# Gated cross-attention and mixture of experts: attention in pairs of batches with row-tiled scores, 13th hidden tile merged

## The edit

The attention goes by pairs of batches. Each batch is two half steps of eight heads; the stack holds heads 0 to 7 in array rows 0 to 63 and heads 8 to 15 in rows 64 to 127, so that a score matmul has 48 (or 51) rows of a 64-row tile, and each pair of matmuls writes two banks. A mask matmul also has 64 rows: there are two for each bank, the second with the halves swapped by a DMA. Row maxima and exponentials take two banks at once. The values of two heads share one 32-row block of PSUM. GpSimd does both normalisations and the last cut of queries and keys. Every loop is written out. The routing of the first four and the next four batches is worked out before the attention ends, that of the last eight after it. In the 13th tile both first-layer products of its 48 rows come from one group of three matmuls.

```diff
-        for n in range(G):                       # scores(b, g), four times a batch
-            pe.matmul(o[:, n * P:(n + 1) * P], stack[0:C_ROW, place(b), 0, G * g + n, :],
-                      stack[0:C_ROW, place(b), 1, G * g + n, :], start=n == 0, stop=False, ...)
-        pe.matmul(o[:, :]..., ident_bf[:], mask_add[:, place(b), 0:P]...broadcast_to([P, G, P]),
-                  start=False, stop=True, ...).then_inc(s_score, 1)
+        for n in range(G):                       # scores(b, h), twice a batch
+            for g in range(2):
+                pe.matmul(score_banks[:, g, n * P:(n + 1) * P], side(b, g, QROWS, 0, G * h + n),
+                          side(b, g, QROWS, 1, G * h + n), start=n == 0, stop=False, ...)
+        add_mask(score_banks, b, 0).then_inc(s_score, 1)
+    def add_mask(o, b, way):
+        for k, held in ((0, mask_add), (1, mask_swap)):
+            for g in range(2):
+                rows_g = slice(64 * g, 64 * g + 64)
+                m = held[rows_g, b // 2 % STACK_RING, b % 2, way * P:(way + 1) * P]
+                mm = pe.matmul(o[:, g, :]..., ident_bf[rows_g, k, :], m...broadcast_to([64, G, P]),
+                               start=False, stop=k == 1, ...)
+        return mm
+    def side(b, g, rows_n, w, i):
+        return stack[64 * g:64 * g + rows_n, b // 2 % STACK_RING, w, i, b % 2 * P:b % 2 * P + P]
-        dve.tensor_reduce(neg_max[:, place(b, 2), G * g:G * g + G], score_bank[g % 2]..., AX.X, ALU.max, ...)
+        dve.tensor_reduce(neg_max[:, b % 2, :, G * h:G * h + G], score_banks[:, :, :]..., AX.X, ALU.max, ...)
-        act_e.activation(probs[:, g, :], prob_bank[g % 2][:, :], ACT.Exp)
+        act_e.activation(probs[:, n % PROB_RING], prob_banks[:, :, :], ACT.Exp, scale=QSCALE)
-            mm = pe.matmul(value_bank[32 * n:32 * n + 32, g * P:(g + 1) * P], v_one[:, place(b), G * g + n, :],
-                           probs[:, g, n * P:(n + 1) * P], start=True, stop=True)
+                    at = 256 * g + 32 * (G * h + n)
+                    mm = pe.matmul(value_bank[32 * n:32 * n + 32, h * P:(h + 1) * P],
+                                   v_one[:, b // 2 % STACK_RING, b % 2, at:at + 32],
+                                   probs[:, (2 * b + h) % PROB_RING, g, n * P:(n + 1) * P],
+                                   start=g == 0, stop=g == 1, ...)
+    def swap_mask(k):                            # SyncE
+        for a in (0, 64):
+            sp.dma_start(mask_swap[a:a + 64, k % STACK_RING], mask_add[64 - a:128 - a, k % STACK_RING])
+    for j in range(FIRST_STEP, LAST_STEP + 1):   # TensorE; -4 to 7
+        scores(2 * j + 2, 0); shifted(2 * j, 0); turn_max(2 * j + 1, ...); weigh_values(2 * j - 1)
+        project_out(j - 2); turn_xn(j + 3)
+        scores(2 * j + 2, 1); shifted(2 * j, 1); turn_values(2 * j - 1); project_qk(j + 3); turn_xn2(j - 3)
+        scores(2 * j + 3, 0); shifted(2 * j + 1, 0); turn_max(2 * j + 2, ...); weigh_values(2 * j); route(j - 3)
+        scores(2 * j + 3, 1); shifted(2 * j + 1, 1); turn_values(2 * j); project_v(j + 2)
+        if j == 6:
+            turn_weights(0, qk_bank)
+        turn_attn(j - 1)
+    if m == TILES - 1:                           # layer1, the 13th tile: z3_bank is not written
+        w, o, done = 0, z1_bank[k], s_z3
+        ...
+        return
```

More of the change, by code:

```diff
@@ L38 @@
 B = 16
+PAIRS = B // 2
 D = 128
@@ L251, in build, with pairs, batches, pair_exists @@
         s_out = sem("s_out")
[L253 to L274, removed]
+        N_FIRST, N_CONST = 16 * 3, 16 * 4
+        FIRST_STEP, LAST_STEP = -4, PAIRS - 1
         def need(eng, s, value):
-            if not isinstance(value, int) or value > 0:
+            if value > 0:
                 eng.wait_ge(s, value)
[L281 to L296, removed]
+        def pairs(k):
+            return min(max(k + 1, 0), PAIRS)
+        def batches(b):
+            return min(max(b + 1, 0), B)
+        def pair_exists(k):
+            return 0 <= k < PAIRS
+        def batch_exists(b):
+            return 0 <= b < B
+        def tile_of(n):
+            return divmod(n, TILES)
+        def routed(n):
+            c, m = tile_of(n)
+            return SHARED_TILE * c + m
         def spans(m):
@@ L302, in spans, with row_dmas, act_of @@
                 yield expert, max(expert * HID - m * P, 0), min((expert + 1) * HID - m * P, P)
[L304 to L350, removed]
+        def row_dmas(n):
+            r = routed(n)
+            return sum(len(list(spans(t % SHARED_TILE))) for t in range(r % WEIGHT_RING, r + 1, WEIGHT_RING))
+        def act_of(n):
+            return act_last[:] if n % TILES == TILES - 1 else act[:, n % Z_RING]
         block = ctx.enter_context(nc.Block())
@@ L371, in fill_stacks @@
[L371 to L382, removed]
@@ L431, in _ @@
[L431 to L445 removed]
+            sp.dma_start(rest_b3[REST3:REST3 + REST, :], expert_cols[0:REST, 1, :]).then_inc(s_const, 16)
@@ L606, in beside @@
-            def beside(m):
-                if m == 0:
-                    scale2((3, 3))
-                if m == 4:
-                    x_lo_part((3, 3))
-            walk_tiles(pool, beside, cut_hidden)
+            for n in range(STACK_RING):
+                for i in range(2):
+                    ones = v_one[:, n, i].rearrange("p (g x) -> p g x", g=2)[:, :, 0:256]
+                    pool.memset(ones.rearrange("p g (h c) -> p g h c", c=32)[:, :, :, DK:DK + 1], 1.0)\
+                        .then_inc(s_pad_v, 1)
@@ new lines, in _ @@
+            for j in range(FIRST_STEP, LAST_STEP + 1):
+                if pair_exists(j - 2):
+                    copy_attn_t(j - 2)
+                if pair_exists(j + 1):
+                    if j + 1 == 0:
+                        act_e.wait_ge(s_pad_v, 1 + 2 * STACK_RING)
+                    copy_v(j + 1)
+                if batch_exists(2 * j + 1):
+                    copy_max_t(2 * j + 1)
+                if batch_exists(2 * j):
+                    exp(2 * j, 0)
+                if pair_exists(j + 3):
+                    copy_xn_t(j + 3)
+                if batch_exists(2 * j - 1):
+                    copy_values(2 * j - 1)
+                if j == 5:
+                    route_exp(0)
+                if j == 7:
+                    copy_weights(0, qk_bank)
+                if batch_exists(2 * j):
+                    exp(2 * j, 1)
+                if j == 7:
+                    route_exp(1)
+                if pair_exists(j - 3):
+                    copy_xn2_t(j - 3)
+                if pair_exists(j + 3):
+                    cut_qk0(j + 3)
+                if batch_exists(2 * j + 2):
+                    copy_max_t(2 * j + 2)
+                if batch_exists(2 * j + 1):
+                    exp(2 * j + 1, 0)
+                if batch_exists(2 * j):
+                    copy_values(2 * j)
+                if pair_exists(j - 3):
+                    copy_logits(j - 3)
+                if batch_exists(2 * j + 1):
+                    exp(2 * j + 1, 1)
+                if pair_exists(j - 3):
+                    cut_x_hi(j - 3)
+                if pair_exists(j):
+                    weights_hi(j)
@@ L913, in route, with stats2 @@
+            def stats2(k):
+                dve.wait_ge(s_x1, k + 1)
+                need(dve, s_stat2, 2 * k)
+                for i in range(2):
+                    dve.bn_stats(bn2[:, i, :], x1[:, 2 * k + i, :]).then_inc(s_bn2, 1)
+                need(dve, s_rstd2, k)
+                for i in range(2):
+                    dve.wait_ge(s_bn2, 2 * k + i + 1)
+                    dve.bn_aggr(mv2[:, i, :], bn2[:, i, :]).then_inc(s_stat2, 1)
             def route(group, first, last):
-                n = slice(0, EARLY) if group == 0 else slice(EARLY, B)
+                n = ROUTED[group]
@@ L1077, in _ @@
+            for n in range(ALL_TILES + 1):
+                if n < ALL_TILES:
+                    gate(n)
+                if n:
+                    weigh(n - 1)
+                behind_attention(n)
+                c, m = tile_of(n)
+                if c and c < CHUNKS and m == LAG + 2:
+                    finish(c - 1)
+            for n in range(ALL_TILES - LATE_TILES, ALL_TILES):
+                late_lo(n)
+            finish(CHUNKS - 1)
         @block.tensor
         def _(pe):
-            def turn_xn(b):
-                pe.wait_ge(s_xn, number(b) + 1)
-                need(pe, s_v_sb, number(b))
-                pe.transpose(in_bank[:, 384:512], xn[:, place(b, 2), :], ident_sb[:]).then_inc(s_xn_t, 1)
@@ new lines, in side, with scores @@
+            def side(b, g, rows_n, w, i):
+                return stack[64 * g:64 * g + rows_n, b // 2 % STACK_RING, w, i, b % 2 * P:b % 2 * P + P]
+            def scores(b, h):
+                k = b // 2
+                if b % 2 == 0 and h == 0:
+                    pe.wait_ge(s_stack[k % STACK_RING], 96 * (k // STACK_RING + 1))
+                    pe.wait_ge(s_swap[k % STACK_RING], 32 * (k // STACK_RING + 1))
```

(116 more changed lines are left out.)

1323 lines of the change are left out of this document (615 added, 708 removed).

## What the kernel has to compute

```python
def _L0_xattn_ref(query, key_in, value, mask, w_q, b_q, ...):
    q, k, v = ...                       # (b, 16 heads, 128, 8)
    scores = jnp.einsum('bhqd,bhkd->bhqk', q, k) / jnp.sqrt(jnp.float32(D_K))
    scores = jnp.where(mask == 0, jnp.float32(-1000000000.0), scores)
    attn = jax.nn.softmax(scores, axis=-1)
    out = jnp.einsum('bhqk,bhkd->bhqd', attn, v)
    ...
    return out @ w_out.T + b_out
def _L0_ffn_ref(x, ...):
    scores = jax.nn.softmax(xf @ gate_w.T, axis=-1)
    _, idx = lax.top_k(scores + gate_b, 2)
    ...                                 # rw: the two scores, 0 elsewhere
    h = jax.nn.silu((jnp.einsum('td,edh->teh', xf, w1) + b1) * (jnp.einsum('td,edh->teh', xf, w3) + b3))
    oe = jnp.einsum('teh,ehd->ted', h, w2) + b2
    return jnp.einsum('te,ted->td', rw, oe) + _expert(xf, sw1, sb1, sw3, sb3, sw2, sb2)
x = x + jnp.tanh(g_xattn[0]) * _L0_xattn_ref(_layernorm(x), ctx_1024, ctx_1024, mask, ...)
x = x + jnp.tanh(g_ffn[0]) * _L0_ffn_ref(_layernorm(x), ...)
```

## Baseline

| | before |
|---|---|
| median of 3 runs | 296.03 us (295.06 to 297.63) |
| span of the profiled execution | 293.4 us |
| instructions | 7166 |
| PE busy | 249.8 us (85%), 1972 matmuls |
| DVE busy | 214.5 us (73%) |
| ACT busy | 191.8 us (65%) |
| POOL busy | 153.3 us (52%) |

### Its profile

One profiled execution on the slowest core, in us unless ns is written; L12 is line 12 of the kernel. 1 busy time (PEld: TensorE's weight loads), 2 busy tenths in 40 slices (PEclk: granted clock), 3 DMA queues, 4 the chain that ended last, 5 costly groups with the idle time before them and its releaser, 6 DMA issues.

```text
span 293.4 us, 7166 instructions
## 1 busy us (share of the span) xinstructions
PE 249.8 (85%) x1972; PEld 181.5 (62%) x1972; DVE 214.5 (73%) x443; ACT 191.8 (65%) x428; POOL 153.3 (52%) x258
## 2 busy tenths in 40 slices
PE   0555899898989988899888869969999999999993
PEld 0332566655656655566554648747888788888862
DVE  6784668787787878778875478896776776776763
ACT  2321566566777656677555669966877888878781
POOL 6696245555555456655422256451576367726670
PEclk9999999999999999999997999997999999999999
DMA  5354675657666655665510298222434344334401
GB/s 149 101 86 77 115 137 117 134 102 117 105 138 136 125 122 99 110 109 102 95 35 4 36 148 143 77 69 80 106 120 128 81 132 143 96 83 131 134 1 36
DMA packets 36387, 29.76 MB, mean 101 GB/s; under 512 B 22608, under 2 KB 29008, under 8 KB 36368
## 3 DMA queue, kind: packets, MB, share of 16 engines
q1 hardware_dynamic: 36304, 29.47, 47.4%
q10 hardware_dynamic: 64, 0.07, 0.1%
HBM read 25.07 MB, written 4.26 MB: 100 GB/s over the span
## 4 chain that ended last, share of the span: by engine, by line
PE 47%; DVE 15%; DMA 14%; issue 8%; POOL 7%; ACT 4%; SPq 2%; DVEq 1%; POOLq 0%; ACTq 0%
DMA stack<-parts_scratch 9%; PE bank L1253 7%; PE bank L1255 7%; PE bank L1254 7%; PE bank L1100 4%; PE bank L1270 3%; PE bank L1263 3%; PE bank L1264 3%; DMA parts_scratch<-qk_parts 3%; PE bank L1103 3%; DVE qk_parts L839 3%; POOL rstd L538 3%; DVE xn L886 2%; PE bank L1114 2%; PE bank L1117 2%
## 5 line engine op out<-in xcount | busy, mean ns | idle before, releaser
L603 POOL TENSOR_TENSOR hid_lo<-hid,hid_hi 128x512 fp32r<-128x512 f32 x44 | 63.5, 1444 | 53.1 <-ACT hid_hi L774 53.0
L1024 DVE SCALAR_TENSOR_TENSOR z<-bank,ecols_sb,z 128x512 f32<-128x512 f32 x52 | 39.0, 750 | 28.6 <-ACT z L763 23.6
L763 ACT ACTIVATE z<-bank,ecols_sb 128x512 f32<-128x512 f32 x52 | 35.6, 685 | 17.3 <-PE bank L1255 16.8
L853 DVE TENSOR_REDUCE neg_max<-bank 128x4 f32<-128x512 f32 x64 | 41.5, 684 | 7.4 <-PE bank L1103 7.3
L1253 PE MATMUL bank<-x_hi,we_hi 128*128 (+1 forms) x104 | 42.5, 409 | 0.0
L1255 PE MATMUL bank<-x_hi,we_lo 128*128 (+1 forms) x104 | 41.7, 401 | 0.0
L1254 PE MATMUL bank<-x_lo,we_hi 128*128 (+1 forms) x104 | 41.5, 399 | 0.0
L658 ACT ACTIVATE probs<-bank 128x512 f32<-128x512 f32 x64 | 36.7, 598 | 3.9 <-PE bank L1117 2.9
L1100 PE MATMUL bank<-stack 96*128 96x128 bf16 x256 | 26.9, 231 | 11.4 <-DMA stack<-parts_scratch 7.4
L774 ACT ACTIVATE hid_hi<-hid 128x512 fp32r<-128x512 f32 x52 | 32.4, 623 | 5.0 <-DVE hid L1041 5.0
L1041 DVE SCALAR_TENSOR_TENSOR hid<-act,ecols_sb,weight_rows 128x512 f32<-128x512 f32 x44 | 34.1, 774 | 2.1 <-DMA weight_rows<-routing_scratch 1.5
(11 more groups left out here) (113 smaller groups left out, 494.6 us busy)
## 6 DMA issues: line engine op xcount, KB each, us to landing
weight_rows<-routing_scratch SPq DMA_DIRECT2D x16, 256.0 KB, 3.6
parts_scratch<-qk_parts SPq DMA_DIRECT2D x16, 192.0 KB, 2.3
stack<-parts_scratch SPq DMA_DIRECT2D x16, 192.0 KB
we_in<-experts SPq DMA_DIRECT2D x16, 156.0 KB, 4.8
xin<-xc SPq DMA_DIRECT2D x16, 128.0 KB, 2.2
mask_in<-mk SPq DMA_DIRECT2D x16, 128.0 KB, 2.2
stack<-parts_scratch SPq DMA_DIRECT2D x16, 128.0 KB
weight_rows<-routing_scratch SPq DMA_DIRECT2D x8, 224.0 KB, 3.1
```

What stands on the lines that cost most here:

```text
L603: pool.tensor_tensor(hid_lo[:, deep(m)], hid[:, twin(m)], hid_hi[:, deep(m)], ALU.subtract)\
L763: act_e.activation(z3[:, twin(m)], z3_bank[twin(m)][:, :], ACT.Identity, bias=ecols_sb[:, 1, m:m + 1]).then_inc(s_z3_sb, 1)
L853: dve.tensor_reduce(neg_max[:, place(b, 2), G * g:G * g + G], score_bank[g % 2][:, :].rearrange("p (h k) -> p h k", h=G), AX.X, ALU.max, n ...
L1024: dve.scalar_tensor_tensor(z[:, twin(m)], z1_bank[twin(m)][:, :], ecols_sb[:, 0, m:m + 1], z3[:, twin(m)], ALU.add, ALU.mult).then_inc(s_z, 1)
```

## On the chip

Slower: a run takes 2.8% more time than it did.

| | before | after |
|---|---|---|
| median | 296.83 us (295.06 to 300.64, 4 runs) | 302.25 us (300.63 to 303.79, 4 runs) |
| span of the profiled execution | 293.4 us | 298.9 us |
| PE / DVE / ACT / POOL busy | 249.8 / 214.5 / 191.8 / 153.3 us | 234.9 / 173.8 / 167.1 / 156.6 us |
| mean granted clock of TensorE | 0.99 | 0.94 |

The ratio is 1.028 (95% interval 1.019 to 1.037): the kernel became slower, by 2 to 4%. The forecast was 263 us. Such a difference from the kernel after is good to about 3 us either way.

What follows compares the result with a forecast made beforehand. The prediction took the attention as paced by its 8.8 us batch step, the expert stage from about 160 us as bound by TensorE; 296 - 22 (attention) - 3 (merged tile) - 8 (routing) = 263 us, 80% range 248 to 284.

Steps and rivals of the forecast that it cites:

- The first chunk's routing now lies inside the attention; I count 8 us back: Expert stage entry: chunk 0's turn, some 14 us late because its routing weights arrive late, comes 8 us earlier.
- a share of 7 us: Attention: the part of the 29 us gain not counted, for the longer fill and tails moving into the expert stage.
- 7.0 us a batch instead of 8.8; 29 us less at most, of which I count 22: Attention: each of 16 batches takes 1.8 us less, 29 us at most, 22 counted after longer fill and moved tails.
- more pairs in flight: Attention: they take the DRAM scratch round trip and the normalise chain off the path; no separate size given.
- The halved score matmuls: Attention, TensorE: paired 64-row tiles halve score matmuls, masks keep their time; 3.7 us a batch becomes about 2.8.
- The way to the slow side that was named: Attention: half-array matmuls do not overlap, TensorE takes 1.7 us more a batch, kernel 300 us; slower by over 1%: 0.09.
- The merged 13th tile, 2.7 us in all: Expert stage: the merged tile saves three matmuls of about 0.22 us a chunk, 2.7 us in all.

## Looking back

### Why the prediction was wrong

The main cause of the slowdown is the entry to the expert stage. From the first expert matmul to the transposes of the first chunk's result the kernel took 50.1 us before and 61.3 us after, 11 us more, where the prediction counted 8 us less. With only the order of this work changed (the last batches' division and residual ahead of the tile's product on VectorE, the last pair's normalisation earlier on GpSimd, the wait for the last slice of weights moved to the 12th tile) the kernel took 290.05 us, ratio 0.987 to the kernel before, against 302.25 us and 1.028. This is 12 us for no work removed, more than the 5.4 us of the slowdown. From the last scores for the exponentials to the transposes of the first chunk's result the order saved 11 us (65.8 to 54.6). On a variant with a slower attention, in which ScalarE issued the DMA of the row maxima, the same edits brought 12 us again. With the wait for the weights moved alone this stretch stayed as it was (66.1 us), though the kernel took 298.06 us, ratio 1.008. That is 6 us less by the ratio, which no wait explains, so the size of the slowdown itself is uncertain by some microseconds.

Step by step:

- **"The first chunk's routing now lies inside the attention; I count 8 us back."** This step failed, and by it the forecast of a faster kernel. The 8 us were not there to be had: in the kernel before TensorE was idle for only 6.2 us of this stretch, 2.6 of them behind the routing's weights and 3.1 behind the second normalisation. The routing of the first eight batches did move into the attention, but what came in its place was not counted. The second normalisation, transpose and routing input of three pairs (six batches) come behind the attention, where it had been two batches. In in-order queues beside the tiles, they made TensorE wait 3.9 and 2.8 us at three transposes and 1.4 us for the last values, with 3.1 us for the last cut weights just ahead of the stretch. The prediction knew that tails move there, and gave them with the longer fill a share of 7 us, taken off the attention's gain; the fill and the entry cost more than the attention brought.
- **"7.0 us a batch instead of 8.8; 29 us less at most, of which I count 22."** The size was half right. Two batches took (126.2 - 53.0) / 5 = 14.6 us, 7.3 us a batch. But 8.8 us came from one pair of rows on the chain of waits, and the transposes of values at 55.31 and 89.51 us, four batches apart, give 8.55. So a batch gained 1.2 us and not 1.8: from the first to the last scores for the exponentials it took 130.4 us before and 111.4 after, 19.0 us less. Of this 2.6 were lost again before the first expert matmul, and the first exponentials' scores came 9.0 us later (39.7 against 30.7 us). So the attention brought 7.4 us, not 22. The 7 us were too little for the fill alone.
- **Why not less than 7.3 us a batch, when no engine is full?** The runs fit a period set largely by a chain of short dependent steps: reduction, GpSimd's cut of the maxima into parts, transpose, copy, DMA into the stack, exponentials. With the maximum rows issued behind the stack, where scores waited over 4 us more in some steps, the kernel was 30 us slower (332.92 us; the mask's swap, also moved ahead in it, took 299.93 us when moved alone). With their DMA issued by ScalarE, which held it for 1.5 us a batch ahead of an exponential, it was 18 us slower (320.57 us), of 24 us that 16 x 1.5 would make. With GpSimd's four short operations replaced by one, 0.8 us less a batch or 13 us in all, it was faster (295.34 us), by 9 us against the kernel after and by 3 us against the kernel with the same attention and the wait for the weights moved. So a longer step cost three quarters of its price in the one case that can be counted, and how much a shorter one gives back is open. A transpose one place later, which took TensorE's wait at that place from 10.2 to 1.4 us, brought nothing (304.55 us). The prediction had said that more pairs in flight take the round trip through DRAM and the normalisation off the path. In the attention they largely did: TensorE's waits for the stack fell from 7.4 us in ten to 3.4 in two. The round trip of the maxima it had not named; TensorE's wait for them rose from 2.2 to 10.2 us.
- **The halved score matmuls.** Right: the 64-row tiles run in pairs, eight heads with their masks in 0.67 us instead of 0.92. The way to the slow side that was named, that they do not overlap, was not the one that happened; its 300 us did not follow from its own terms either (9 us a batch instead of 8.8 adds 3 us, the expert stage takes 11 off: 288 us). TensorE's busy time fell by 15 us and VectorE's by 41 us, but it turned into gaps.
- **The merged 13th tile, 2.7 us in all.** Seen once: the chunk between the second and the third turn took 27.0 us instead of 27.8. From the third to the fourth turn it was 20.6 us instead of 20.3, so of the 2.7 us only 0.8 can be shown.
- **A cost that no step had**: gaps can lower the clock. The mean granted clock was 0.94 where it had been 0.99. In the kernel after, TensorE idled 2.14 us and then ran at 1.2 GHz of 2.4 (granted 0.50 from 100 to 102 us), 32 value matmuls in 1.94 us, where the same 32 took 1.08 us eight microseconds later:

```profile
99.12 0.30 PE L1072 MATMUL bank<-ident_bf,max_parts 128*48 128x128 bf16 x1 [2.14 <-POOL max_parts L453]
99.35 1.94 PE L1056 MATMUL bank<-probs,v_one 128*32 128x128 f32 x32
...
107.12 1.08 PE L1056 MATMUL bank<-probs,v_one 128*32 128x128 f32 x32
```

Not every such gap did this: behind one of 2.42 us, at 144.8 us, the same 32 took 1.08 us. What the clock cost in all was not measured apart from the gaps.

The later start, 9.0 us, is the second loss, and no run took it back. The first scores came at 27.0 instead of 19.9 us. SyncE's queue shows where the 7.1 us are. The stack's first issues, before and after:

```profile
13.81 1.09 SPq L380 DMA_DIRECT2D stack<-parts_scratch  x3
```

```profile
17.98 2.21 SPq L323 DMA_DIRECT2D stack<-parts_scratch  x6
```

The first store of cut queries and keys, now of a pair and not of one batch, is issued 3.5 us later (14.92 instead of 11.46 us), its landing takes 0.7 us more, and from the stack's issue to the scores it is 9.0 us instead of 6.1. The mask's swap issued first left the first scores at 27.2 us, held by the stack, so the swap is not the cause. The DMA engines are busy for 83% of the time from 15 to 30 us (43% of that stretch before), and the pair's stack is twice a batch's. That a smaller first fill would help is argued from this and was not tried.

### What to carry to other kernels

Before counting an engine's saved time, name the ring of dependent short steps that sets a pipelined stage's period, and price what is on it; here 1.5 us a batch put ahead of ScalarE's exponentials cost 18 us, and 41 us less work on VectorE was worth little. A deeper pipeline moves its tail into the next stage and lengthens its fill: count both, batch by batch, in the in-order queues they land in, and put the tail's short operations ahead of the next stage's long ones. Take a period from many steps and not from two rows of the chain. A wait that is taken out by itself may only move to the next one: look at the time between two landmarks around it, and choose the first of them behind everything that the edit does not touch.

### What was not expected of the hardware

- Issuing is not free for the engine that issues: two DMAs of 6 KB each, into three partitions, held ScalarE for 1.5 us, as long as one and a half exponentials of 128x1024 (1.02 us each). On SyncE they take the same 1.5 us, with no computing instruction behind them.
- A small DMA behind a large one in the same queue lands late: 12 KB issued right behind 768 KB made the exponentials' scores wait 4.2 and 4.5 us in two steps, where they waited 0.5 us at most when the small one went first.
- TensorE's clock fell to half behind a gap of 2.1 us though it was busy for 84% of the stretch around it (90 to 120 us), and did not behind another of 2.4 us. So a kernel with less work for TensorE can also run that work slower.
